# Maxima of both halves transposed and joined from PSUM, their first row placed by ScalarE, group 1's query copies interleaved

## What was changed

The joining instruction (`join_maxima`, tile `mxx`) is gone. TensorE transposes the maxima of both halves, 8 x 128 each, into one PSUM bank, and VectorE's `take_maxima` takes the larger of the two there and writes `mt`, in place of a copy. The row of maxima of group 0 is moved by a DMA that ScalarE issues between the high parts of the last keys' two halves; it was issued by SyncE behind twelve transfers of queries. On ScalarE the high part of group 1's queries is copied after two of group 0's four heads are laid, and group 1's heads are laid in pairs behind the high parts of groups 2 and 3. On VectorE the low parts of group 1 come behind tile 3 and not behind tile 0.

```diff
--- before.py
+++ after.py
@@ -221,7 +221,6 @@
     decay_all = at("decay_all", small, [P, ET])
     tg = at("tg", small + 8, [P, 1])
     mx = at("mx", small + 16, [P, 2, HALF, GH * QT])
-    mxx = at("mxx", small + 48, [P, 2, GH * QT])
     w_maa1 = at("w_maa1", places["maa1"], [P, ET, 5 * MIX])
 
 
@@ -349,7 +348,7 @@
     query_copied, query_placed = sem("query_copied"), sem("query_placed")
     query_filled, query_high, query_low = sem("query_filled"), sem("query_high"), sem("query_low")
     mask_made, rows_set, q_ones_set = sem("mask_made"), sem("rows_set"), sem("q_ones_set")
-    scores_filled, scores_read, max_ready, max_turned = (sem(n) for n in ("scores_filled", "scores_read", "max_ready", "max_turned"))
+    scores_filled, scores_read, max_turned = (sem(n) for n in ("scores_filled", "scores_read", "max_turned"))
     max_taken, scored, exp_done = (sem(n) for n in ("max_taken", "scored", "exp_done"))
     max_placed = [sem(f"max_placed{g}") for g in range(G)]
     pv_done, added, summed, sum_inverted = sem("pv_done"), sem("added"), sem("summed"), sem("sum_inverted")
@@ -510,7 +509,6 @@
         for g in range(G - 1):
             place_keys(g)
         place_queries(N_LAID, G)
-        place_max(0)
         place_keys(G - 1)
         for g in range(1, G):
             place_max(g)
@@ -775,18 +773,32 @@
             act.wait_ge(fr_filled, n + 1)
             act.activation(rr[:, 2 * n:2 * n + 2, :].rearrange("p m q -> p (m q)"), bank[:, 4 + n, :], ACT.Tanh,
                            scale=0.5).then_inc(rr_ready, 1)
-        for g in range(G):
+        def query_high_part(g):
+
             act.wait_ge(query_filled, g + 1)
             act.activation(q_part[:, 0, g, :], bank[:, KQ - g % 2, 0:Q], ACT.Copy).then_inc(query_high, 1)
-            if g < N_LAID:
-
-                act.wait_ge(query_high, g + 1)
-                act.wait_ge(q_ones_set, 1)
-                for j in range(GH):
-                    for n in range(2):
-                        act.activation(q_rows[QUAD * n:QUAD * (n + 1), g, j, :],
-                                       q_part[QUAD * j:QUAD * (j + 1), 0, g, :].bitcast(F32), ACT.Copy).then_inc(query_copied, 1)
+
+        def lay_query(g, j):
+
+            act.wait_ge(query_high, g + 1)
+            act.wait_ge(q_ones_set, 1)
+            for n in range(2):
+                act.activation(q_rows[QUAD * n:QUAD * (n + 1), g, j, :],
+                               q_part[QUAD * j:QUAD * (j + 1), 0, g, :].bitcast(F32), ACT.Copy).then_inc(query_copied, 1)
+
+        query_high_part(0)
+        for j in range(GH):
+            lay_query(0, j)
+            if j == 1:
+                query_high_part(1)
+        for g in range(N_LAID, G):
+            query_high_part(g)
+            lay_query(1, 2 * (g - N_LAID))
+            lay_query(1, 2 * (g - N_LAID) + 1)
         key_parts(G - 1, 0)
+        act.wait_ge(max_taken, 1)
+        act.dma_start(q_rows[MAX_ROW:MAX_ROW + 1, 0, :, :].bitcast(F32).rearrange("o j (q l) -> o (j q) l", l=P),
+                      mt[:].bitcast(F32)).then_inc(max_placed[0], 16)
         key_parts(G - 1, 1)
 
         for g in range(G):
@@ -1060,20 +1072,17 @@
             dve.wait_ge(scores_filled, tile + 1)
             g, i = tile // NS, tile % NS
             n = i // HALF
+            if i == 0 and g >= 2:
+                dve.wait_ge(max_turned, g - 1)
             dve.reduce_max(mx[:, g % 2, i % HALF, n:n + 1], bank[:, tile % 2, :], AX.X).then_inc(scores_read, 1)
-
-        def join_maxima(g):
-            dve.wait_ge(scores_read, (g + 1) * NS)
-            if g >= 2:
-                dve.wait_ge(max_turned, g - 1)
-            dve.tensor_tensor(mxx[:, g % 2], mx[:, g % 2, 0, :], mx[:, g % 2, 1, :], ALU.max).then_inc(max_ready, 1)
 
         def take_maxima(g):
 
             dve.wait_ge(max_turned, g + 1)
             if g >= 1:
                 dve.wait_ge(max_placed[g - 1], 16)
-            dve.tensor_copy(mt[:], bank[0:GH * QT, turn_bank(g), 0:P]).then_inc(max_taken, 1)
+            dve.reduce_max(mt[:], bank[0:GH * QT, turn_bank(g), 0:HALF * P].rearrange("n (h l) -> n l h", h=HALF),
+                           AX.X).then_inc(max_taken, 1)
 
         def invert_sum(g):
 
@@ -1092,14 +1101,12 @@
                 take_maxima(TURN_BEHIND[tile])
             maximum(tile)
             made = tile - READ_AFTER
-            if tile == 0:
+            if tile == 3:
                 query_low_part(1)
             if made in QUERY_AT and QUERY_AT[made][1] == ET - 1:
                 query_low_part(QUERY_AT[made][0])
             if made in LAST_KEYS and LAST_KEYS[made] % ET == ET - 1:
                 key_parts(G - 1, LAST_KEYS[made] // ET - (G - 1) * HALF)
-            if tile % NS == NS - 1:
-                join_maxima(tile // NS)
         take_maxima(G - 1)
         for g in range(G - 1):
             invert_sum(g)
@@ -1470,9 +1477,10 @@
 
         def turn_maxima(g, tile):
 
-            pe.wait_ge(scores_read, tile)
-            pe.wait_ge(max_ready, g + 1)
-            pe.transpose(bank[0:GH * QT, turn_bank(g), 0:P], mxx[:, g % 2], ident[:]).then_inc(max_turned, 1)
+            pe.wait_ge(scores_read, max(tile, (g + 1) * NS))
+            for h in range(HALF):
+                ins = pe.transpose(bank[0:GH * QT, turn_bank(g), h * P:(h + 1) * P], mx[:, g % 2, h, :], ident[:])
+            ins.then_inc(max_turned, 1)
 
         def scores_again(step):
```

## The program it belongs to

```python
Q = (hidden_states @ Wq.T).reshape(B, Tt, 16, 32).transpose(0, 2, 1, 3)
K = (a @ Wk.T).reshape(B, Ta, 16, 32).transpose(0, 2, 1, 3)
V = (a @ Wv.T).reshape(B, Ta, 16, 32).transpose(0, 2, 1, 3)
scores = jnp.einsum('bhtd,bhsd->bhts', Q, K) * scale
scores = jnp.where(mask, scores, jnp.float32(-jnp.inf))
attn = jax.nn.softmax(scores, axis=-1)
out = jnp.einsum('bhts,bhsd->bhtd', attn, V)
out = out.transpose(0, 2, 1, 3).reshape(B, Tt, D) @ Wo.T
return hidden_states + jnp.tanh(gate) * out
```

## Where the time went without the edit

| | |
|---|---|
| median of 3 runs | 324.38 us (323.25 to 325.06) |
| profiled execution, its own time | 325.46 us |
| its span, slowest core (the eight: 320.8 to 323.7) | 323.7 us |
| TensorE busy | 292.3 us, 90% |
| VectorE busy | 201.7 us, 62% |
| ScalarE busy | 101.3 us, 31% |
| GpSimd busy | 129.9 us, 40% |
| share of the chain that ended last: PE, DVE, DMA, ACT | 83%, 5%, 4%, 4% |
| join of maxima `mxx<-mx`, shortest / median / longest of 4 | 0.167 / 0.273 / 2.304 us |

### Its profile

How to read it: one execution, slowest core, us unless ns; L and a number is a source line. 1 busy time by engine, 2 the same in 40 slices (tenths; PEclk the granted TensorE clock), 3 DMA queues, 4 the chain that set the end, 5 groups by cost and what they waited for, 6 DMA issues and landing times.

```text
span 323.7 us, 3792 instructions; the slowest of 8 cores (320.8 to 323.7 us)
## 1 busy us (share of the span) xinstructions
PE 292.3 (90%) x1374; PEld 174.3 (54%) x1374; DVE 201.7 (62%) x354; ACT 101.3 (31%) x170; POOL 129.9 (40%) x93
## 2 busy tenths in 40 slices
PE   0478999989999999999999999998796979999995
PEld 0424548843353546333558648886552645565664
DVE  1498989897996777961441373124668474767434
ACT  2142224973220001102340161105410424546550
POOL 1003544359455753750741000040004591878770
PEclk9978999998888868888888888888599587999999
DMA  7999756999872395203000856740003800000001
GB/s 144 288 324 315 227 133 166 266 340 288 197 233 68 76 241 119 86 0 130 0 2 0 211 116 138 156 102 0 0 8 90 179 20 2 0 3 1 3 2 65
DMA packets 17091, 38.34 MB, mean 118 GB/s; under 512 B 2750, under 2 KB 4703, under 8 KB 16688
## 3 DMA queue, kind: packets, MB, share of 16 engines
q1 hardware_dynamic: 16784, 37.03, 42.1%
q10 hardware_dynamic: 288, 1.06, 1.4%
HBM read 29.87 MB, written 1.06 MB: 96 GB/s over the span
## 4 chain that ended last, share of the span: by engine, by line
PE 83%; DVE 5%; DMA 4%; ACT 4%; SPq 2%; issue 1%; POOL 0%; ACTq 0%; DVEq 0%
PE bank L1125 14%; PE bank L1326 11%; PE bank L1373 9%; PE bank L1466 6%; PE bank L1136 5%; PE bank L1488 5%; PE bank L1508 4%; PE bank L1243 3%; PE bank L1170 3%; PE bank L1316 3%; PE bank L1305 3%; DMA xtok<-in_xtok 3%; PE bank L1297 2%; PE bank L1533 2%; SPq L501 2%; PE bank L1444 2%
## 5 line engine op out<-in xcount | busy, mean ns | idle before, releaser
L1063 DVE TENSOR_REDUCE mx<-bank 128x1 f32<-128x512 f32 x64 | 42.0, 686 | 21.4 <-PE bank L1466 20.5
L575 POOL TENSOR_TENSOR rs<-st,r_sb 128x514 f32<-128x514 f32 x32 | 37.8, 1184 | 32.1 <-DVE st L927 21.9
L803 ACT ACTIVATE pt<-bank 128x1024 f32<-128x1024 f32 x32 | 31.4, 1024 | 34.0 <-PE bank L1488 33.2
L927 DVE TENSOR_TENSOR_SCAN st<-bank,kv 128x256 f32<-128x256 f32 x64 | 40.3, 673 | 0.0
L1466 PE MATMUL bank<-k_rows,q_rows 97*128 97x512 f32 x64 | 33.5, 568 | 6.1 <-ACT q_rows L787 2.7
L606 POOL TENSOR_TENSOR acc<-acc,pt 128x1024 f32<-128x1024 f32 x15 | 35.8, 2388 | 4.0 <-ACT pt L803 3.1
L1326 PE MATMUL bank<-w_Wv,c 128*128 128x512 f32 x64 | 37.0, 722 | 0.0
L1373 PE MATMUL bank<-c,w_Wk 128*128 128x512 f32 x64 | 35.1, 680 | 0.0
L917 DVE TENSOR_TENSOR kv<-vb,bank 128x512 f32<-128x512 f32 x32 | 21.8, 682 | 4.0 <-DMA vb<-v_rows 1.9
L1466 PEld LDWEIGHTS bank<-k_rows,q_rows 97*128 97x128 f32 x64 | 13.3, 223 | 18.8 <-issue 12.2
L1488 PE MATMUL bank<-q_rows,k_rows 98*128 98x256 f32 x128 | 21.0, 311 | 2.3 <-DMA q_rows<-mt 2.0
(11 more groups left out here) (186 smaller groups left out, 484.7 us busy)
## 6 DMA issues: line engine op xcount, KB each, us to landing
vb<-v_rows SPq DMA_DIRECT2D x16, 512.0 KB, 7.5
k_rows<-k_part SPq DMA_DIRECT2D x48, 128.0 KB
w_Wv<-in_Wv SPq DMA_DIRECT2D x2, 1024.0 KB, 10.6
ctok<-in_ctok SPq DMA_DIRECT2D x2, 1024.0 KB, 12.6
w_Wk<-in_Wk SPq DMA_DIRECT2D x2, 1024.0 KB, 12.6
c<-in_cT SPq DMA_DIRECT2D x2, 1024.0 KB, 19.4
w_Wo<-in_Wo SPq DMA_DIRECT2D x2, 1024.0 KB, 12.1
xtok<-in_xtok SPq DMA_DIRECT2D x2, 512.0 KB, 6.4
```

What stands on the lines that cost most here:

```text
L575: pool.tensor_tensor(rs[:, u % NRS], st[:, u % 2], r_sb[:, u // NPAIR, :].unsqueeze(1).to_broadcast([P, PAIR, OWN]), ALU.mult).then_inc(rs ...
L803: act.activation(pt[step % NPT][:].rearrange("p (e j) q -> p e (j q)", e=2), bank[:, e:e + 2, :], ACT.Exp, scale=SCALE).then_inc(exp_done, 1)
L927: ins = dve.tensor_tensor_scan(st[:, u % 2, i, 1:OWN], bank[:, WPS + m // 2, m % 2 * KV:(m % 2 + 1) * KV], kv[:, u % 2, i, :], 0.0, ALU.mu ...
L1063: dve.reduce_max(mx[:, g % 2, i % HALF, n:n + 1], bank[:, tile % 2, :], AX.X).then_inc(scores_read, 1)
```

## Forecast, written ahead of the run

The prediction took TensorE to bound this part, with three stops and a halved clock behind each. Gains of 1.2 + 1.8 + 1.3 + 2.7 = 7.0 us gave 317.4 us, range 313.8 to 320.8.

## Measured

Run time went down by 3.4%.

The changed kernel takes 314.09 us (median of 9 runs, 313.12 to 315.19), beside 324.98 us for the kernel before; the ratio is 0.9663, with a 95% interval of 0.9624 to 0.9701. That is 10.9 us less. In some executions the cores of one die get a lower clock, or one core comes far behind the others; the ratios leave these out, and of experiment 1 only one timed run is left.

A forecast was written before the change was run, and what follows sets the result against it.

The forecast's parts named there:

- First stop: TensorE idles 2.74 us behind group 1's query copies; reordering copies and subtraction was to gain about 1.2 us net.
- Second stop: Ahead of the second scores TensorE idles 1.79 us for group 0's maxima; issuing their transfer from ScalarE gains 1.8 us.
- Third stop: VectorE's join holds group 1's transpose back 1.86 us; removing it, less 0.6 us for its replacement, gains 1.3 us net.
- Half clock: Behind the stops the clock reads 0.50, costing 4 to 5 us; some 60% was expected back, 2.7 us.
- After each stop the clock is halved: Premise for all three TensorE stops: the granted clock falls to 0.50 behind each, costing 4 to 5 us together.
- The strongest way to slower: Moved subtraction stops TensorE its whole 1.78 us, last key copy late, clock halved over more tiles: 326.5 us; slower 0.02.

The follow-up runs named there:

- experiment 1: Changed kernel with group 0's row of maxima issued by SyncE again, behind twelve query transfers; 291.27 us, one run, beside 287.91 for the changed kernel on another chip.

## Looking back

### Why the prediction was right in direction and too small

The main cause of the 10.9 us is that TensorE no longer stands still at two of three places and stands half as long at the first, and that each of these stops had been paid twice, by its length and by a granted clock of 0.50 (1.2 GHz) behind it. From the first query product to group 2's transpose core 0 gained 11.1 us: 4.9 us of less idle time, and 6.2 us because the same matmuls ran at a higher granted clock. The forecast was 317.4 us with a range of 313.8 to 320.8; the measured 314.09 us lies 0.3 us inside its lower end. The terms for the three stops came as forecast, 4.3 us in all and 4.6 measured; the clock term was less than half of what it gave, and that the time still lies in the range is partly luck.

- **First stop (TensorE waits 2.74 us behind the copies of group 1's queries), forecast 1.2 us net.** The high part of group 1's queries is copied earlier and the subtraction of the low parts comes behind tile 3. TensorE's idle time from the first query product to group 0's transpose fell from 4.1 to 2.7 us, 1.4 us, and the subtraction that was moved stops it for 1.31 us in place of 2.74: as forecast. With only this order undone the stretch is 3.0 us longer again: 1.4 us of idle time, and 1.6 us because the clock falls behind the stop of 3.02 us (0.70 in the mean of the three microseconds behind it).
- **Second stop (the second pass waits 1.79 us for group 0's row of maxima, which a DMA brings), forecast 1.8 us.** Measured 1.8: from group 0's transpose to the second pass 3.26 us and not 5.06. With only the transfer put back behind the twelve on SyncE's queue, that stretch took 5.05 us again, and the following one 2.4 us more, with a clock of 0.50: this part is worth 4.2 us.
- **Third stop (group 1's transpose waits 1.86 us for VectorE's join of the maxima), forecast 1.3 us net.** The idle time of its stretch fell by 1.8 us. Group 1's join took 2.30 us because it reads two tensors from SBUF and GpSimd was in an addition that reads SBUF: it ended at 264.34 us, with that addition (264.32). The forecast set it against the 0.17 to 0.28 us of the other three; those of groups 2 and 3 met an addition too, but near its end. In three kernels with this join, on all cores, 72 joins met an addition, and each ended 0.02 or 0.03 us behind it. Made as a reduction of one source, with nothing else changed, the join took 0.17 us in the midst of an addition, and the kernel before got 3.1 us faster. The Trainium skill, SBUF — State Buffer, "Who interferes with whom", says that an instruction of VectorE with two SBUF inputs contends with GpSimd's reads and that a `tensor_reduce` never does; the runs agree on both, with 2.30 us beside 0.17. The forecast 0.6 us for the second transposes and the larger reductions (0.38 us for both transposes, 0.41 us for the reduction against the copy's 0.28) came to 0.45: so much shorter are the stretches outside the join's own when one transpose and the join are put back in the changed kernel. Net 1.4, as forecast.
- **Half clock, forecast 2.7 us back of 4 to 5: this is the term that was mis-sized.** It gave 6.2 us: 1.2 in the stretch of the first stop, 2.3 behind the second and 2.6 behind the third. The forecast had 1.9 (five tiles at 1.28 us against 0.9; the trace has three at that distance), less than 1.7, and 1.7 (one pair of steps). And the pool was discounted to 60%, for which no row gave a reason. Behind the second and third, once removed, the clock reads 1.00. That standing still is the cause was shown on the kernel before: with unused matmuls put in the three stops and nothing else edited, the clock stayed at 1.00 on all cores, and with only the third stop removed, by the one-source join, the stretch behind it, from group 1's to group 2's transpose, took 15.11 us in place of 17.94. The Trainium skill, TensorE: Matmul & The Clock Gate, "What's actually happening", says that the clock is set by how busy the array has lately been, with 1.2 GHz as its idle level and 2.4 GHz as its busy one; the traces agree, with 0.50 behind the stops and 1.00 behind the fills.
- **After each stop the clock is halved** was the forecast's premise, and it is not general. In later traces of the changed kernel, with the clock at 1.00 ahead of it, the moved subtraction stops TensorE for 1.63 us, and the clock stays at 1.00 on all eight cores. With the transfer put back on SyncE's queue the same execution has this stop and one of 1.56 to 1.70 us ahead of the second pass, and only the second brings 0.50. What makes the difference was not tested.
- **The strongest way to slower**, a stop of the full 1.78 us, a late last key copy and a clock that stays low, did not come about. The stop of 1.31 to 1.63 us came, without a fall of the clock. The last key copy did wait for the transfer's issue (1.39 us on ScalarE), but nothing on TensorE waited for it.

The three parts, undone one at a time in the changed kernel, cost 4.2 (the transfer), 3.0 (the order of the copies) and 0.4 us (the join) in these stretches, 7.6 together, while the whole change brings 10.2 us on the two chips where they were run. The rest is the join: worth 3.1 us alone on the kernel before, it is worth 0.4 once the other two parts have moved it to a later point of GpSimd's addition, where it takes 0.94 to 1.14 us; and 4.2, 3.0 and 3.1 make 10.3. What it would be worth with only one of them in place wasn't run, nor was the changed order with the join as a one-source reduction, which would save the second transposes.

### What to carry to other kernels

Price a stop of TensorE by its length plus what the granted clock loses behind it, read from windows of a few microseconds: here two stops of 1.8 us cost another 2.3 to 2.8 us each in clock. The length of the stop alone doesn't give it: one of 1.63 us cost none on any core, and one of 0.53 to 0.75 us cost none on seven cores and 1.3 us on the eighth. A tiny two-source operation of VectorE on SBUF that feeds TensorE is a risk while GpSimd reads SBUF; a one-source reduction of the same data took 0.17 us and removed the wait for nothing, while the way taken here, two transposes and a reduction from PSUM, removed it for 0.45 us. A short transfer that the next pass waits for is worth a queue of its own, when the usual one has a row of other issues ahead of it; the price was an issue of 1.07 to 1.39 us on ScalarE, by core, against 0.71 us on SyncE.

### What the runs showed that was not expected

- The price of the join hangs on the phase between two engines: 2.30 us, 1.17 us and 0.94 us for the same instruction in three kernels, and 0.17 us for its one-source form.
- The same kernel's time differs by 9% between measurements: 324.98 us in the first, 298.1 and 298.6 us on two chips later, with mean granted clocks of 0.86 to 0.88 and 0.95 to 0.98. In the first the clock reads 0.81, between the two levels, through whole windows, also in the changed kernel's first stretch:

```profile
226.00:229.00 3.00, 2.09 (x8) 1.37 (x7) 2.82 (x6) 0.82 (x3) 0.00 (x0) 0.81 0.00 0
229.00:232.00 3.00, 2.60 (x10) 2.26 (x11) 2.76 (x6) 1.22 (x3) 0.00 (x0) 0.81 0.00 0
232.00:235.00 3.00, 3.00 (x9) 1.63 (x8) 1.19 (x2) 1.05 (x3) 0.00 (x0) 0.81 0.00 0
```

  That stretch took 23.41 us there and 21.17 where the clock was 1.00. The ratio of the change was the same, 0.9663 and 0.9657. The 0.81 doesn't belong to the chip as a whole: in five of the changed kernel's twelve executions in the first measurement two of the eight cores had a mean clock of 0.99 to 1.00 and took 280 to 284 us, as on the later chips, beside 0.88 to 0.90 and 308 to 313 us on the other six, the other two of the same die among them. Where the 0.81 comes from was not tested. The Trainium skill, TensorE: Matmul & The Clock Gate, "Seeing it yourself", describes a peak-current limit that takes a whole die to 13/16 of 2.4 GHz; 0.81 is that share, but in those five executions a whole die was not held, and no run here shows that it was this limit.
- Filling a stop with unused matmuls kept the clock, but what the fill was longer than the wait came on top (5.98 us and not 5.06 between group 0's transpose and the second pass): the slowest core gained 0.3%, with an interval that reaches 1.0, and the median of the eight cores' spans fell by 2.7 us.
